# One-hot row lookup of a DLRM tower: all one-hot columns on VectorE, 128-row groups, another order of the tiles

## The edit

It replaces most of the schedule at once:

- A tenth table, one of 1,250 rows, joins the looked-up ones; the gathers go from 68 to 64. Tables are padded with zero rows and laid on 128 partitions: 8 row groups for 1,000 rows, 10 for 1,250 (82 groups in all, 72 before).
- Every one-hot column is made by VectorE, by `tensor_scalar` with the row id as a per-partition scalar in SBUF; before, the row id was broadcast from PSUM in a `tensor_tensor`, and ScalarE had 22 of the 72 columns. The one-hot tile has two buffers, and TensorE waits once per half table.
- The table ring has three buffers. The gathered rows have two tile buffers instead of four.
- The dense part of layer 1 stays in PSUM and the pair part accumulates on it; the copy to SBUF and the 16 additions by VectorE are gone, and the bias goes into ScalarE's Relu.
- TensorE's order after the lookups differs. A fill (up to four gathers, transposed and copied into `XT`) now holds features of all 128 samples, where before it held quarters. The last tile's writes and read-backs are issued by SyncE, ScalarE and GpSimd.

```diff
-HOT = [f for f in range(NTBL) if ROWS[f] == min(ROWS)]
+HOT = [f for f in range(NTBL) if ROWS[f] == min(ROWS)] + [0]
-HP = HROWS // HJ
-ACT_J = [[5, 6, 7] if o in (1, 3, 5, 7) else [6, 7] for o in range(NH)]
+HJ = [-(-ROWS[f] // P) for f in HOT]
+HALF = [n // 2 for n in HJ]
+TBUF = 3
...
-        table = sb("table", [HP, 2, HJ, D])
-        onehot = sb("onehot", [HP, HJ, B], fp32r)
+        table = sb("table", [P, TBUF, JMAX, D])
+        onehot = sb("onehot", [P, 2, JMAX, B], fp32r)
...
             def load_table(o):
-                if o >= 2:
-                    sp.wait_ge(low_ready, o - 1)
+                if o >= TBUF:
+                    sp.wait_ge(low_ready, o - TBUF + 1)
...
             def load_ids(o):
-                    sp.wait_ge(hot_dve, made(DVE_J, o - IDS_RING))
-                    sp.wait_ge(dist_ready, made(ACT_J, o - IDS_RING))
+                    sp.wait_ge(onehot_made, 2 * (o - IBUF + 1))
...
             for n, (t, gathers) in enumerate(FILLS):
+                if t >= 2:
+                    pool.wait_ge(transposed, PER_TILE * (t - 1))
...
+            def lookup(o):
+                pe.wait_ge(low_ready, o + 1)
+                if o >= 2:
+                    pe.wait_ge(look_out, o - 1)
+                for j in range(HJ[o]):
+                    if j % HALF[o] == 0:
+                        pe.wait_ge(onehot_made, 2 * o + j // HALF[o] + 1)
...
             for o in range(NH):
                 lookup(o)
+                if o >= 1:
+                    transposes(o - 1)
...
+            for n in range(0, 4):
+                grams(n)
             pe.wait_ge(w_in, 16 * W_LOADS)
+            for n in range(4, 8):
+                grams(n)
             transposes(9)
-            grams(0, 0)
             transposes(10)
-            grams(0, 1)
+            layer1(0)
             transposes(11)
+            layer2(0)
+            for n in range(8, 12):
+                grams(n)
             transposes(12)
+            layer1(1)
             transposes(13)
+            grams(12)
+            layer2(1)
             transposes(14)
+            grams(13)
+            layer1(2)
             transposes(15)
+            grams(14)
+            layer2(2)
             transposes(16)
             transposes(17)
+            grams(15)
+            grams(16)
...
         @block.vector
+            def compare(o, half):
+                if half == 0:
+                    dve.wait_ge(ids_all_in[o % IBUF], 16 * (o // IBUF + 1))
+                if o >= 2 and half == 0:
+                    dve.wait_ge(onehot_used, o - 1)
+                for j in range(half * HALF[o], (half + 1) * HALF[o]):
+                    c = first_id(HJ[o]) + j
+                    last = nc.vector.tensor_scalar(onehot[:, o % 2, j, :], ids_all[:, o % IBUF, :], row_id[:, c:c + 1],
+                                                   None, ALU.is_equal)
+                last.then_inc(onehot_made, 1)
...
+            for o in range(NH):
+                compare(o, 0)
+                lower_part(o)
+                compare(o, 1)
...
             for o in range(NH):
-                if o >= 1:
-                    distances(o)
-                    empty_fill(o - 1)
-                compare(o)
                 if o + 1 < NH:
                     higher_part(o + 1)
+                empty_lookup(o)
...
+                if o >= 1:
+                    empty_fill(o - 1)
```

More of the change, by code:

```diff
@@ L22 @@
 NH, NC = len(HOT), len(COLD)
-HROWS = min(ROWS)
-HJ = 8
-HP = HROWS // HJ
-PE_J = [0, 1, 6, 2, 5, 7, 3, 4]
-ACT_J = [[5, 6, 7] if o in (1, 3, 5, 7) else [6, 7] for o in range(NH)]
-DVE_J = [[j for j in PE_J if j not in ACT_J[o]] for o in range(NH)]
-MAX_ACT_J = max(len(js) for js in ACT_J)
+HJ = [-(-ROWS[f] // P) for f in HOT]
+KINDS = sorted(set(HJ))
+JMAX = max(HJ)
+HALF = [n // 2 for n in HJ]
 HID1, HID2 = 512, 256
@@ L44, with gram_steps @@
 NB = QUAD // SPB
-GRP = P // QUAD
-NQTR = P // QUAD
+GRP = 4
 QG = (NC - 1) // GRP
[L51 to L56, removed]
+BASE = [sum(ROWS[COLD[i]] for i in range(c)) for c in range(NC)]
+TBUF = 3
+IBUF = 3
+WARM_UP = 16
+REST = (NC - 1) % GRP
+FILLS = [(t, cs) for t in range(NT - 1) for cs in ([0, 1, 2, 3], [4, 5, 6, 7], [8, 9, 10, 11], [12, 13, 14, 15])]
+PER_TILE = len(FILLS) // (NT - 1)
+FILLS += [(NT - 1, list(range(1 + REST)))] + [(NT - 1, list(range(1 + REST + QG * i, 1 + REST + QG * (i + 1)))) for i in range(NQ)]
+FILLS = FILLS[:-1] + [(NT - 1, FILLS[-1][1][:-1]), (NT - 1, FILLS[-1][1][-1:])]
 NFILL = len(FILLS)
+assert NC == 16 and QG == 3 and REST == 3
 NGRAM = NT * NB + 1
[L59 to L72, removed]
+def gram_steps(n):
+    t, i = min(n // NB, NT - 1), n - NB * min(n // NB, NT - 1)
     if t < NT - 1 or i < NB - 1:
-        return range(SPB * i, SPB * (i + 1))
+        return t, range(SPB * i, SPB * (i + 1))
     first = SPB * (NB - 1) + (i - NB + 1) * SPB // 2
-    return range(first, first + SPB // 2)
-def made(tiles, o):
-    return sum(len(js) for js in tiles[:o + 1])
+    return t, range(first, first + SPB // 2)
 def pair_rows():
@@ L97, in pair_rows, with first_id, slot_of_column @@
     return rows
+def first_id(n):
+    return sum(k for k in KINDS if k < n)
+def slot_of_column():
+    return [64 * (c // 64) + 2 * (c % QUAD) + (c // QUAD) % 2 for c in range(P)]
 def dlrm_tower(nc, ids_cold, ids_hot, dense, cold_table, hot_tables, w1pairs, w1dense, b1, w2, b2, w3, out):
@@ L174, in dlrm_tower @@
         ids_in = sem("ids_in")
-        ids_all_in = [sem(f"ids_all_in{i}") for i in range(IDS_RING)]
+        ids_all_in = [sem(f"ids_all_in{i}") for i in range(IBUF)]
         dense_in = sem("dense_in")
-        table_in = [sem("table_in0"), sem("table_in1")]
-        w1_in = sem("w1_in")
+        table_in = [sem(f"table_in{i}") for i in range(TBUF)]
+        w1d_in = sem("w1d_in")
         w_in = sem("w_in")
@@ L192, in dlrm_tower @@
         low_ready = sem("low_ready")
[L193 to L196, removed]
+        onehot_made = sem("onehot_made")
+        onehot_used = sem("onehot_used")
         look_out = sem("look_out")
@@ L218, in dlrm_tower @@
         out_done = sem("out_done")
[L220 to L229, removed]
+        W_LOADS = 5
         def write_products(eng, t, q, written):
-            c = 64 * (q % 2) + QUAD * (q // 2)
-            eng.dma_start(gram_dram[t, :, :, c:c + QUAD],
+            eng.dma_start(gram_dram[t, :, :, q * QUAD:(q + 1) * QUAD],
                           gram[q * QUAD:q * QUAD + F, t % 2, q % 2, :, :]).then_inc(written, 16)
@@ L286, in _ @@
             sp.dma_start(w3_sb[:, :], w3.partition_broadcast(P)).then_inc(w_in, 16)
-            for o in range(5, NH):
+            for o in range(6, NH):
+                load_ids(o)
                 load_table(o)
[L289 to L293, removed]
+            for t in range(NT - 1):
+                sp.wait_ge(gram_in, NB * (t + 1))
                 for q in range(NQ):
[L296 to L303, removed]
+                    write_products(sp, t, q, gram_out[t])
+                sp.wait_ge(gram_out[t], 16 * NQ)
+                if t >= 2:
+                    sp.wait_ge(h1_done, M1 * (t - 1))
                 for k in range(KT):
                     read_back(sp, t, k)
-                if t < NT - 1:
-                    read_diagonal(sp, t)
+                read_diagonal(sp, t)
+            sp.wait_ge(gram_in, NGRAM)
+            write_products(sp, NT - 1, 0, gram_out[NT - 1])
+            write_products(sp, NT - 1, 1, gram_out[NT - 1])
+            sp.wait_ge(gram_out[NT - 1], 16 * 2)
+            sp.wait_ge(gram_out_act, 16)
+            sp.wait_ge(gram_out_pool, 16)
+            sp.wait_ge(h1_done, M1 * (NT - 2))
+            read_back(sp, NT - 1, 0)
+            read_back(sp, NT - 1, 2)
             sp.wait_ge(y_in, NT)
@@ L315, in _ @@
             nc.gpsimd.memset(ident[:, :], 0.0).then_inc(id_zero, 1)
-            nc.gpsimd.iota(row_id_i[:, :], pattern=[[1, HJ]], base=0, channel_multiplier=HJ).then_inc(iota_ready, 1)
+            for n in KINDS:
+                c = first_id(n)
+                nc.gpsimd.iota(row_id_i[:, c:c + n], pattern=[[1, n]], base=0, channel_multiplier=n).then_inc(iota_ready, 1)
             pool.wait_ge(id_zero, 1)
@@ L350, in transposes @@
                 for i, c in enumerate(gathers):
-                    last = nc.tensor.transpose(tp_ps(n)[:, i * P:(i + 1) * P], rows[:, t, c, :], ident[:, :])
+                    last = nc.tensor.transpose(tp_ps(n)[:, i * P:(i + 1) * P], rows[:, t % 2, c, :], ident[:, :])
                 last.then_inc(transposed, 1)
@@ L359, in lookup, with grams @@
                     pe.wait_ge(look_out, o - 1)
[L360 to L371, removed]
-                        transposes(o)
-            def dense_layer1(m):
-                nc.tensor.matmul(h1_bank[m][:, :], w1s[:, m * P:(m + 1) * P],
-                                 denseT[:, :, :].rearrange("d t p -> d (t p)"), start=True, stop=True).then_inc(dense_done, 1)
-            def grams(t, i):
```

(170 more changed lines are left out.)

223 lines of the change are left out of this document (54 added, 169 removed).

## The program it belongs to

```python
e = stack([tbl_f[ids[:, f]] for f in range(26)], axis=1)      # 512 x 26 x 128
combined = concatenate([dense[:, None, :], e], axis=1)        # 512 x 27 x 128
inter = einsum('bfd,bgd->bfg', combined, combined)            # pair products of each sample
z = concatenate([dense, inter[:, TRIU_I, TRIU_J], dense], axis=1)   # 128 + 351 + 128
h = maximum(z @ W_top1 + b_top1, 0)                           # 607 -> 512
h = maximum(h @ W_top2 + b_top2, 0)                           # 512 -> 256
y = h @ W_top3                                                # 256 -> 1
```

## Baseline

| | before |
|---|---|
| time, median of 3 runs (range) | 144.19 us (143.92 to 146.46) |
| span of the profiled execution | 140.5 us |
| TensorE matmul busy | 103.6 us (74%) |
| VectorE busy | 63.2 us (45%) |
| ScalarE busy | 66.1 us (47%) |
| GpSimd busy | 71.4 us (51%) |
| bytes moved by DMA | 16.09 MB, mean 115 GB/s |
| chain that ended last | DMA 62%, of it table loads 51% |

### Its profile

The page is one execution under the profiler, slowest core; times in us unless marked ns, Lnnn a source line. Parts: engine busy times, 40 slices in busy tenths (PEclk is TensorE's granted clock), DMA queues, the critical chain, the costliest instruction groups (busy, mean ns, idle before and its releaser), DMA issues.

```text
span 140.5 us, 2278 instructions
## 1 busy us (share of the span) xinstructions
PE 103.6 (74%) x892; PEld 80.9 (58%) x892; DVE 63.2 (45%) x128; ACT 66.1 (47%) x93; POOL 71.4 (51%) x77
## 2 busy tenths in 40 slices
PE   5910985946997219735995598999996998968791
PEld 5900753814856016514774275588886887848590
DVE  5443329049190066092856549024554133542332
ACT  4215059076592093295919779545642333312020
POOL 2378787787787787777777777780000000020100
PEclk9998577797589965895599959999999999999999
DMA  2674444594575644544444421220522614345100
GB/s 46 187 190 159 148 162 149 173 233 147 177 227 156 183 146 162 159 144 157 148 148 154 139 58 40 61 56 23 80 31 72 90 34 75 53 78 80 42 13 1
DMA packets 19255, 16.09 MB, mean 115 GB/s; under 512 B 12845, under 2 KB 15145, under 8 KB 19245
## 3 DMA queue, kind: packets, MB, share of 16 engines
q1 hardware_dynamic: 16842, 11.14, 27.5%
q0 software_dynamic: 2272, 4.56, 13.0%
q10 hardware_dynamic: 130, 0.26, 0.7%
HBM read 14.45 MB, written 1.50 MB: 114 GB/s over the span
## 4 chain that ended last, share of the span: by engine, by line
DMA 62%; SPq 13%; PE 8%; ACT 8%; DVE 5%; issue 2%; DVEq 0%
DMA table<-in_tbl 51%; DMA gram_dram<-gram 10%; SPq L234 7%; SPq L243 5%; DVE low L516 4%; ACT high L640 3%; ACT XT L631 2%; PE h L503 2%; PE gram L390 2%; DMA Z<-gram_dram 2%; PE tp L351 1%; ACT XT L663 1%; SPq L248 1%; PE aux L417 1%; PE gram L366 1%
## 5 line engine op out<-in xcount | busy, mean ns | idle before, releaser
L323 POOL DMA_INDIRECT rows<-in_cold_table,cold_row x68 | 69.0, 1015 | 24.4 <-issue 20.4
L366 PE MATMUL gram<-onehot,high 125*128 125x512 f32 x72 | 39.0, 542 | 26.9 <-DVE onehot L528 14.5
L366 PEld LDWEIGHTS gram<-onehot,high 125*128 125x128 f32 x72 | 17.8, 247 | 37.8 <-DVE low L516 21.3
L368 PE MATMUL gram<-onehot,low 125*128 125x512 f32 x72 | 35.3, 490 | 0.0
L528 DVE TENSOR_TENSOR onehot<-ids_all,aux 125x512 fp32r<-125x512 int32 x50 | 30.7, 681 | 0.4 <-DMA ids_all<-in_ids_hot 0.4
L516 DVE TENSOR_TENSOR low<-table,high 125x1024 fp32r<-125x1024 f32 x9 | 11.1, 1233 | 39.7 <-ACT high L640 39.7
L640 ACT CAST high<-table 125x1024 fp32r<-125x1024 f32 x9 | 9.4, 1045 | 34.8 <-DMA table<-in_tbl 34.8
L631 ACT COPY XT<-tp 128x512 f32<-128x512 f32 (+1 forms) x16 | 16.7, 1047 | 10.7 <-PE tp L351 10.7
L368 PEld LDWEIGHTS gram<-onehot,low 125*128 125x128 f32 x72 | 17.9, 249 | 3.5 <-issue 0.5
L541 DVE COPY gram<-gram 128x216 f32<-128x216 f32 (+1 forms) x34 | 11.0, 365 | 17.5 <-PE gram L390 14.3
L390 PE MATMUL gram<-XT 128*59 128x54 f32 x512 | 16.6, 220 | 0.4 <-ACT XT L631 0.3
(11 more groups left out here) (31 smaller groups left out, 53.9 us busy)
## 6 DMA issues: line engine op xcount, KB each, us to landing
table<-in_tbl SPq DMA_DIRECT2D x9, 500.0 KB
ids_all<-in_ids_hot SPq DMA_DIRECT2D x8, 250.0 KB
gram_dram<-gram SPq DMA_DIRECT2D x15, 91.1 KB
rows<-in_cold_table,cold_row POOLq DMA_INDIRECT x68, 3.9
w1p<-in_w1pairs SPq DMA_DIRECT2D x1, 702.0 KB
w1d<-in_w1dense SPq DMA_DIRECT2D x1, 512.0 KB, 17.5
w_sb<-in_w SPq DMA_DIRECT2D x1, 512.0 KB
Z<-gram_dram SPq DMA_DIRECT2D x8, 58.5 KB
```

The costliest lines, as they stand in the source:

```text
L323: pool.indirect_dma_start(rows[:, t, c, :], None, cold_table, bass.IndirectOffsetOnAxis(ap=cold_row[:, t, c:c + 1], axis=0)).then_inc(rows ...
L366: nc.tensor.matmul(look_bank[o % 2][:, :], high[:, o % 2, j, :], onehot[:, j, :], start=(i == 0), stop=False)
L368: last = nc.tensor.matmul(look_bank[o % 2][:, :], low[:, o % 2, j, :], onehot[:, j, :], start=False, stop=(i == HJ - 1))
```

## Measured

New time over old: 0.949, so faster.

The changed kernel took 137.11 us (median of 4, 136.23 to 137.39) against 144.69 us for the kernel before (143.92 to 146.46). The ratio is 0.949, with a 95% interval of 0.943 to 0.956: 5% faster. Ratios leave disturbed executions out, while the medians and ranges hold all of them.

A forecast was written before the change was run, and what follows sets the result against it. Table loads were taken to bound the first 90 us, at half-busy DMA engines. Lookups ending at 62 us, a tail of 64 and 3 for the slower clock gave a 129 us span; 3.7 more made 133 us, range 124 to 147.

The forecast's parts named there:

- the two sums behind the end of the lookups: Lookups: 12.7 MB of loads, some 60 us at 190 to 230 GB/s; 32 gathers plus start and landing, 51 us.
- The main cause: Table loads: waits of 13 to 18 us a pair shrink by asking one table earlier and using 128 partitions, not 125.
- The end of the lookups: Last lookup: said to end at 62 us of the span instead of 89.
- The second sum: Gathers before the last lookup: (1015 ns + 0.3 issue) x 32 plus start and landing, 51 us.
- The price of a compare: VectorE's one-hot compares: up to 0.48 us each, fitting into the 5.3 us that four gathers take.
- The rival of 148 us: VectorE in the lookups: compares keep 681 ns, last lookup ends at 77 us, time 148 us; slower overall had chance 0.15.
- The estimate of 0.35 us: VectorE's compare in its new form: about 0.35 us, with one SBUF source running at two elements a cycle.
- The tail: After the last lookup: 64 us in the new order, plus some 3 us for the slower clock after waits.
- the 3 us: Tail after the last lookup: some 3 us added for the slower clock after waits.
- The last addend: Between span and time: 3.7 us more, as before, taking 129 us to 133.

## Review

### Why the prediction was right, and where its terms missed

The prediction was 133 us, in a range of 124 to 147, faster; the time is 137.1 against 144.7. The cause was among those named, but the two sums behind the end of the lookups were not what ended them, so that the nearness of the number is in part luck. Point by point, by the traces and the runs.

**The main cause.** The kernel is faster because the table rows and the id broadcasts are laid on 128 partitions instead of 125. That one edit, put alone into the kernel before, took it from 146.2 to 119.8 us (ratio 0.833). With it undone the changed kernel took 165.3 us instead of 137.1. A third table buffer alone, with tables on 125 partitions, changed nothing (ratio 0.999). In the changed kernel's trace the busy share of the DMA engines between 20 and 30 us is 1.06, where it was 0.59, and a table lands in 7.8 us; the last lookup ends at 65.2 us instead of 90.2, and at 58.2 with the row groups alone. Whether the tables or the id broadcasts count for more was not tested. The Trainium skill, "DMA: Bandwidth & Descriptors", section "Why a DMA increments its semaphore by 16 and not by 1", says that the largest divisor of the outer dimension up to 16 sets the number of DMA engines; that makes 5 for 125 and 16 for 128. The runs agree with it; no row here names the engines that a transfer used.

**The end of the lookups: said 62 us, was 65.2, and by another limit.** The 62 us rested on 12.7 MB at the 190 to 230 GB/s of the kernel before, some 60 us. The bytes were right (12.8 MB up to 65.2 us) and the rate was not: 9.4 MB of them moved in the first 34 us, at 277 GB/s, and after that the DMA engines were busy 0.35 of the time. The second sum, 51 us for 32 gathers, took 1015 ns for a gather from the kernel before. In the changed kernel the 64 gathers take 1176 ns on average, one of them 4.79 us, and the 32nd starts only at 56.0 us. What ended the lookups was TensorE: it waited 6.5 us for gathered rows, up to 33.65 us, and from then until the last lookup for nothing longer than 0.3 us.

The late start of those gathers comes from the new compare. With the compare that reads its row id from PSUM put back, the longest gather was 1.97 us, at nearly the same load of the DMA engines (0.98 against 1.06 between 20 and 30 us), and the last of all started 6.4 us earlier (91.5 against 97.9 us). In the kernel before with 128-row groups, at 1.04, the longest was 1.93 us. The prediction left this out. In the changed kernel VectorE works without a pause up to 30.4 us; between 10 and 30 us the gathers take 1.2 to 4.8 us, and the next ones 0.94 us. The Trainium skill, "SBUF — State Buffer", section "Who interferes with whom", describes such a stall: a `tensor_scalar` can run in a mode that takes the port pair shared with GpSimd for the whole instruction, and GpSimd then lacks that port for generating its descriptors. The trace agrees in the lengths of the gathers; no row here shows the mode or the port.

**The price of a compare: left open up to 0.48 us, was 0.41 us in a row (0.48 by the mean of its rows).** The bound held, and VectorE did not set the pace: from 37 us on, a table takes TensorE 5.0 us. The rival of 148 us, that a compare keeps its 681 ns, was worth much less than said. The run with that compare took 140.1 us, since eight such compares take 4.86 us and not 8 x 0.68. The estimate of 0.35 us drawn from the Trainium skill, "VectorE: DVE Perf Modes", was too low too. The section "The perf-mode tier table" has 1227 ns for 2048 fp32 elements; at two elements for each cycle of the page's 0.96 GHz that leaves a fixed part of some 160 ns, and with it the estimate would be 0.43 us for 512 elements.

**The tail: said 64 + 3 us, was 70.2.** The mechanism was right: TensorE's new order puts products behind the wait for another tile's return through DRAM. Layer 1 of tile 0 started 17.3 us after the last lookup (said 17). Then each stage was some 3 us late: tile 2's products out at +29.9 (said 27), their return at +40.7 (said 38), the last tile's products out at +52.1 (said 49), the last round 18.1 us (said 15). The first 3 us are layer 1 of tile 0 at the lower level of TensorE's clock (1.2 GHz): 5.5 us instead of the 2.9 that it took with tile 2's products put ahead of it, after a wait of 5.6 us in which the engine did nothing (granted clock 0.57 on average from 80 to 90 us). This was in the sum as the 3 us. The last 3 us were not: the write of the last products took 5.7 us to land (3.1 before), and the last layer 1 ran mostly at the lower level (4.45 us against 3.05; granted clock 0.52 from 120 to 130 us). With tile 2's products put ahead of layers 1 and 2 of tile 0, and the last tile's ahead of layers 1 and 2 of tile 2, the kernel took 130.5 us (ratio 0.899 to the kernel before, against 0.949 for the changed kernel), which shows what the order costs. The first of the two reorderings alone gave 133.6 us, with an interval that touches the changed kernel's.

**The last addend: said 3.7 us between span and time, was 1.9.** 3.7 was the median of several runs less the span of another, shorter execution. The time of an execution less its own span is 1.8 to 1.9 us wherever both are known.

The sums: 62 + 67 + 3.7 = 133 as said, 65.2 + 70.2 + 1.9 = 137.3 for the execution profiled, whose runs have a median of 137.1. No miss turned the direction, but the forecast gave the gain to two things together, the row groups and loads asked for one table earlier, without saying which counts. Row groups alone give 0.833; the rest of the change costs 17 us against that.

Where those 17 us go is seen in part only. Against the kernel before with 128-row groups, the last lookup ends 7.0 us later (65.2 against 58.2), and the last tile's products are copied out 17.7 us later (117.3 against 99.6); what follows them is the same (18.1 and 19.3 us). The two reorderings together brought those products out at 110.1 us, 7.2 of the 17.7 us, about what TensorE had stood idle for two returns through DRAM (5.6 and 1.7 us). The tenth table, the slower gathers and fills that serve all four quarters of a tile at once are what is left to explain the rest; they were not run one by one.

### What to carry to other kernels

- Look at the busy share of the DMA engines while something waits for a load. At half, with loads in flight all the time, try the shape of the transfer before its depth. Here a deeper ring gave nothing, and 24 padded rows a table, to fill 128 partitions instead of 125, gave 17%.
- When VectorE gets a faster SBUF-to-SBUF form, look at what GpSimd does meanwhile. Here 0.20 us less for each compare delayed the last gather by 6.4 us, and the kernel gained at most some 3 us by it.
- Where an engine's order is fixed, put nothing that waits for a round trip ahead of work that starts the next, longer one. And price a run of equal instructions by the stretch they fill together, not by the mean of their records.

### What the hardware showed unexpectedly

The last tile's products took 3.1 us to land in the kernel before, against 5.7 us in the changed kernel, 6.0 in the kernel before with 128-row groups and 6.0 in the changed kernel with both reorderings. The kernel before issues these writes alike with either row grouping, three on SyncE and one on GpSimd, so the split over the issuing engines isn't the cause; the cause stays open. Also, gathers of about 1.9 us appear even with the compare from PSUM (1.88, 1.97 and 1.86 us at 20, 27 and 33 us), each of them across the subtraction that makes the low part, a two-input operation in SBUF of 1.2 us; that it is the cause was seen in the timeline and not tested.
